# Attention and experts on eight cores: steps of two heads instead of four, with the replicated operands of six of eight groups read back from DRAM

## The chip, the cores and the metric

The kernel runs as one program on all 8 cores of one Trainium2 chip; each core does two of the sixteen sequences, and no core talks to another. The metric is the device time of the slowest core in microseconds (us). The profile shows one execution, on its slowest core.

## The reference

One transformer layer with relative positions and a mixture of experts, batch 16, length 256, width 128, 16 heads of 8 dimensions, all in float32:

```python
q, k, v = w @ Wq.T, w @ Wk.T, w @ Wv.T        # split in 16 heads of 8
rp = sinusoids(2 * 256 - 1, 128) @ Wr.T        # split in 16 heads
AC = einsum('bhid,bhjd->bhij', q + u_bias, k)
BD = rel_shift(einsum('bhid,hjd->bhij', q + v_bias, rp))
x = layernorm(w + softmax((AC + BD) / sqrt(8)) @ v)
gates = softmax(x @ Wg + bg)                   # 8 experts, the best two are kept
x = layernorm(x + sum over the best two of gate * (relu(x @ W1[e] + b1[e]) @ W2[e] + b2[e]))
```

## The kernel before

Each core holds 512 tokens (2 sequences). The attention's scores are made in 16 **steps** (`for s in range(STEPS)`). A head has only 8 dimensions, so several heads, both sequences and the high and low parts of float32 numbers share the 128 rows of one matmul. A **group** is `SH` = 4 neighbouring heads; there are `SG` = 4 groups. The 16 steps are 2 halves of the queries x 4 groups x 2 quarters (`scores_at`, L237). One step makes 4 tiles of 128 x 256 scores (16 queries x 4 heads x 2 sequences each) in two PSUM banks, and two such pairs of banks alternate.

For a group four operands are needed, with the group's 32 rows replicated in the four strips of 32 partitions:

- `keys` (L118): the keys, once as rounded high parts and once as low parts, so that `content(s)` (L390 to L400) takes two matmuls per tile, 8 in a step;
- `table` (L119): the projected relative positions, shifted by one more column in each strip. `relative(s)` (L402 to L422) takes 32 narrow matmuls per step from it;
- `key_rows` (`spread_keys`, L269 to L275): the queries, spread over heads and sequences by a mask. A row of groups serves two steps. The first is made by VectorE (DVE), the others by GpSimd (POOL);
- `rel_rows` (`spread_relative`, L660 to L668): the same for the relative part, by VectorE.

All four come from projections that TensorE (PE) makes directly in replicated form (`project_queries`, `project_keys`, L353 to L365), and the tables of groups 1 to 3 from one projection that ScalarE (ACT) copies in 24 pieces (`copy_tables`, L910 to L918).

What sets the order is the order in which each engine's program is written. In step s:

- PE: `content(s)`, which from step 2 on waits for the exponentials of step s-2, whose banks it overwrites, and for `key_rows_made`; then `turn_probs(s-2)` (8 transposes, L424 to L433); in steps 6, 10 and 14 `value_products` (L435 to L451); then `relative(s)`.
- DVE: `copy_turned(s-2)` (L690), `row_maxima(s)` (L786, one reduction over 1024 columns), and in every second step `spread_relative` for a later row.
- ACT: `copy_turned(s-2)`, `take_exps(s)` (4 exponentials, L952), then `round_weights(s)` (L947 to L950), which rounds one of the 16 expert weight blocks to its high part and waits for that block's load into `raw`.
- POOL: in a loop over the weight blocks k, `spread_keys` of the row k/2 + 1 ahead of every second k (L331 to L336), and in each k the low part of block k (`w_low`, L337 to L340), which waits for `round_weights(k)`.
- SyncE (SP) issues the loads: inputs, tokens, small ones, and then the 16 weight blocks of 256 KB (L298 to L318). ACT issues `wT` and `later`.

After the steps comes the expert part: 64 chunks (`hidden`, `expert_out`) with VectorE, ScalarE and GpSimd splitting the hidden values in high and low parts. It needs the scores of the last step only some chunks in.

## Time and profile before

| | us |
|---|---|
| the two runs shown | 151.53 and 164.7 (median 158.12) |
| the profiled execution, device time | 151.11 |
| its span, slowest core (5) | 149.3 |
| spans of the other cores | 148.7 to 149.3 |
| PE, DVE, ACT, POOL busy in the span | 137.2, 111.4, 99.1, 75.1 |

The span runs from the first to the last instruction on the core; the device time holds 1.8 us more around it. Busy times overlap, so that they say what an engine did and not what it cost; what sets the end is read from the chain that ended last and, for one stage, from the order of starts and ends in the timeline. A name such as `raw` stands for a tile; "idle before" is the time in which the engine waited, and behind it what ended the wait.

### The profile page before, as it was taken

To read this page: it belongs to the slowest core of one execution; us is meant where nothing else is said; L and a number is where in the kernel's file an instruction comes from. 1 tells how busy PE (TensorE), PEld (TensorE's weight loads), DVE (VectorE), ACT (ScalarE), POOL (GpSimd) and SP (SyncE) were. 2 spreads that over 40 slices of the span, in tenths; PEclk is the share of its full clock that TensorE was granted. 3 is DMA by queue.
4 is the path that set the end of the run, shared out by engine and by line. 5 is a ranking of instruction groups with operands and counts; after the bars stand their busy time and mean duration, and the time that the engine had idled before them with its cause. 6 is when DMAs were issued, how large, how long until landed. Compare 5 with 4: busy or idle time off the path is not lost.

```text
span 149.3 us, 5069 instructions; the slowest of 8 cores (148.7 to 149.3 us)
## 1 busy us (share of the span) xinstructions
PE 137.2 (92%) x2088; PEld 121.1 (81%) x2088; DVE 111.4 (75%) x252; ACT 99.1 (66%) x229; POOL 75.1 (50%) x79
## 2 busy tenths in 40 slices
PE   7899789999999999999999959999999998999950
PEld 7365667779978989998899848999989987999930
DVE  0276897678357492767936999998988999999952
ACT  3269978958536666469974766479669765687610
POOL 8000545956083472636441616566676555766630
PEclk9999999999999999999999999999999999999998
DMA  4897001222230220000000000000000000001001
GB/s 116 187 303 258 20 13 59 75 75 70 70 79 0 75 70 4 7 0 4 0 4 4 0 0 4 4 4 0 0 2 4 0 0 0 4 0 38 1 0 35
DMA packets 7335, 5.95 MB, mean 40 GB/s; under 512 B 656, under 2 KB 6032, under 8 KB 7312
## 3 DMA queue, kind: packets, MB, share of 16 engines
q1 hardware_dynamic: 7024, 5.24, 12.3%
q10 hardware_dynamic: 288, 0.39, 1.0%
q8 instruction: 16, 0.26, 0.9%
q14 instruction: 7, 0.06, 0.1%
HBM read 5.37 MB, written 0.26 MB: 38 GB/s over the span
## 4 chain that ended last, share of the span: by engine, by line
PE 57%; DVE 21%; issue 8%; ACT 6%; DMA 4%; POOL 0%; DVEq 0%; SPq 0%; ACTq 0%
PE ps L416 17%; PE ps L399 10%; PE ps L431 9%; DVE h_high L844 6%; PE ps L447 5%; DMA table_sb<-table_in_dram 4%; DVE x_sb L856 4%; ACT table L917 3%; PE ps L595 2%; PE ps L592 2%; PE ps L580 2%; PE ps L579 2%; PE ps L593 2%; PE ps L578 2%; PE ps L355 1%
## 5 line engine op out<-in xcount | busy, mean ns | idle before, releaser
L294 POOL TENSOR_TENSOR h_low<-h_full,h_high 128x256 fp32r<-128x256 f32 x48 | 35.8, 765 | 21.7 <-DVE h_high L844 21.7
L962 ACT ACTIVATE probs<-ps,neg_max 128x256 f32<-128x256 f32 x64 | 25.1, 478 | 19.2 <-DVE neg_max L792 17.6
L1032 ACT ACTIVATE h_full<-ps,small 128x256 f32<-128x256 f32 x64 | 29.0, 476 | 12.6 <-PE ps L580 8.6
L416 PE MATMUL ps<-table,rel_rows 128*32 128x4 f32 (+60 forms) x1024 | 31.9, 275 | 0.0
L416 PEld LDWEIGHTS ps<-table,rel_rows 128*32 128x32 f32 x1024 | 24.9, 110 | 5.8 <-issue 1.8
L792 DVE TENSOR_REDUCE neg_max<-ps 128x4 f32<-128x1024 f32 x15 | 18.3, 1223 | 10.6 <-PE ps L416 10.6
L844 DVE CAST h_high<-h_full 128x256 fp32r<-128x256 f32 x64 | 21.3, 358 | 2.0 <-ACT h_full L1032 1.7
L273 POOL TENSOR_TENSOR key_rows<-q_key,first_in 128x1024 fp32r<-128x1024 f32 x7 | 15.2, 2173 | 12.3 <-DVE q_key L650 12.3
L399 PE MATMUL ps<-keys,key_rows 128*128 128x256 f32 x128 | 19.4, 294 | 0.5 <-issue 0.4
L399 PEld LDWEIGHTS ps<-keys,key_rows 128*128 128x128 f32 x128 | 16.3, 189 | 3.9 <-issue 3.5
L578 PE MATMUL ps<-xh,w1h 128*128 128x256 f32 x64 | 19.2, 300 | 0.0
L339 POOL TENSOR_TENSOR w2l<-raw,w2h 128x512 fp32r<-128x512 f32 x8 | 10.2, 1283 | 17.6 <-ACT w2h L950 17.6
L592 PE MATMUL ps<-h_high,w2h 128*128 128x256 f32 x64 | 18.5, 290 | 0.0
L339 POOL TENSOR_TENSOR w1l<-raw,w1h 128x512 fp32r<-128x512 f32 x8 | 10.5, 1315 | 15.9 <-ACT w1h L950 15.9
L595 PE MATMUL ps<-h_low,w2h 128*128 128x256 f32 x64 | 18.2, 284 | 0.3 <-POOL h_low L294 0.3
L431 PE MATMUL ps<-later,probs 128*128 128x128 f32 x128 | 16.7, 273 | 1.8 <-DVE probsT L695 1.7
L580 PE MATMUL ps<-xh,w1l 128*128 128x256 f32 x64 | 18.0, 282 | 0.0
L579 PE MATMUL ps<-xl,w1h 128*128 128x256 f32 x64 | 18.0, 281 | 0.0
L593 PE MATMUL ps<-h_high,w2l 128*128 128x256 f32 x64 | 17.9, 280 | 0.0
L695 DVE COPY probsT<-ps 128x512 f32<-128x512 f32 x17 | 11.5, 682 | 6.9 <-PE ps L447 5.5
L431 PEld LDWEIGHTS ps<-later,probs 128*128 128x128 f32 x128 | 14.3, 141 | 2.2 <-ACT probs L962 1.9
L667 DVE TENSOR_TENSOR rel_rows<-q_rel,first_in 128x1024 f32<-128x1024 f32 (+3 forms) x9 | 13.6, 1510 | 0.0
(91 smaller groups left out, 237.2 us busy)
## 6 DMA issues: line engine op xcount, KB each, us to landing
raw<-W_dram SPq DMA_DIRECT2D x16, 256.0 KB, 6.3
table_sb<-table_in_dram SPq DMA_DIRECT2D x1, 320.5 KB, 6.4
wT_sb<-wT_dram ACTq DMA_DIRECT2D x1, 256.0 KB, 3.9
wtok_sb<-w_tok_dram SPq DMA_DIRECT2D x1, 256.0 KB, 8.1
out_dram<-out_sb SPq DMA_DIRECT2D x2, 128.0 KB, 2.0
first_in<-queries_in_dram SPq DMA_DIRECT2D x1, 152.0 KB, 3.6
later<-later_in_dram ACTq DMA_DIRECT2D x1, 128.0 KB, 6.6
small<-small_in_dram SPq DMA_DIRECT2D x1, 28.0 KB, 6.2
```

The lines of the kernel that those rows point to most:

```text
L294: return engine.tensor_tensor(h_low[:, n % HBUF, :], h_full[:, n % FBUF, :], h_high[:, n % HBUF, :].bitcast(F32), ALU.subtract)
L399: nc.tensor.matmul(ps[:, bank, cols], rows.rearrange("p i h b -> p (i h b)"), keys[:, sg, k, :], start=k == 0 and t % 2 == 0, stop=False)
L416: last = nc.tensor.matmul(ps[g * STRIP:g * STRIP + n * SR, bank, cols.start + j0:cols.start + j1], lhs, table[:, sg, window:window + j1 - ...
L431: last = nc.tensor.transpose(ps[:, T_BANK + jh, t * P:(t + 1) * P], probs[:, e % 2, t, jh * P:(jh + 1) * P], ident)
L578: nc.tensor.matmul(o, w1h[:, e, part], xh[:, half, :], start=True, stop=False)
L579: nc.tensor.matmul(o, w1h[:, e, part], xl[:, half, :], start=False, stop=False)
L580: nc.tensor.matmul(o, w1l[:, e, part], xh[:, half, :], start=False, stop=True).then_inc(h_done, 1)
L592: nc.tensor.matmul(o, high, h_high[:, m % HBUF, :], start=c == 0, stop=False)
L595: nc.tensor.matmul(o, high, h_low[:, m % HBUF, :], start=False, stop=c == FC - 1).then_inc(h_used, 1)
L844: nc.vector.tensor_copy(h_high[:, n % HBUF, :], h_full[:, n % FBUF, :]).then_inc(h_high_done, 1)
L962: last = nc.scalar.activation(probs[:, s % 2, t, :], ps[:, bank, cols], ACT.Exp, bias=neg_max[:, s % 2, t:t + 1], scale=1.0)
L1032: nc.scalar.activation(h_full[:, n % FBUF, :], ps[:, h_bank(n), 0:PTOK], ACT.Relu, bias=b1_sb[:, n % CHUNKS:n % CHUNKS + 1], scale=1.0).th ...
```

## The change

**What it does.**

- The steps keep their number (16), their 4 tiles and their 128 x 256 shape, but a group is now 2 heads, there are 8 groups, and a step is one half of the queries of one group (`STEP_Q` = 128, `SCORE_STEPS` = 1). A group has 16 rows, which stand 8 times in the 128 partitions: all four products of high and low parts then fit in one matmul, and `content` takes 4 matmuls in a step instead of 8. `relative` keeps 32 matmuls, each 4 columns wider or so.
- Every step has its own `key_rows` (128 x 512, by POOL from step 1 on) and its own `rel_rows` (128 x 544 or 512, by DVE two steps ahead), in 4 slots instead of 2.
- Groups 0 and 1 (`DIRECT` = 2) are projected in replicated form by PE, as before. For groups 2 to 7 the queries, the relative queries, the keys and the tables of all heads are projected once (`project_all`, `project_tables`), copied by ACT and DVE, stored in DRAM, and loaded again with each row replicated. The six groups are loaded in three ranges (`RANGES`: group 2; groups 3 and 4; groups 5 to 7) by SP, with a 4-block load of weights behind the first.
- The three stores of tables are issued by POOL (L447 to L449 of the changed kernel) ahead of its loop; all other stores and loads by SP. Tokens, small inputs and the later weight blocks are issued behind the ranges.
- ACT's 24 narrow table copies go; ACT gets copies of all queries, relative queries, keys and tables instead.

**GpSimd's queue** around the first steps, before. `key_rows` is the spread of queries, `w1l` the low part of a weight block:

```order
L273 TENSOR_TENSOR key_rows<-q_key,first_in 128x1024 [waits q_low]
L339 TENSOR_TENSOR w1l<-raw,w1h 128x512 [waits w_high] x2
L273 TENSOR_TENSOR key_rows<-q_key,first_in 128x1024 [waits scores_done,q_low]
L339 TENSOR_TENSOR w1l<-raw,w1h 128x512 [waits w_high] x2
L273 TENSOR_TENSOR key_rows<-q_key,first_in 128x1024 [waits scores_done,q_low]
```

and the same place of the changed kernel, from the stores of the tables on:

```order
L447 DMA near_dram<-all_tables 128x262 [waits all_tables_copied,gap_zeroed]
L448 DMA near_dram<-all_tables 128x254
L449 DMA far_dram<-all_tables 128x524
L316 ISA
L316 TENSOR_TENSOR key_rows<-q_direct,first_in 128x512 [waits q_low]
L467 TENSOR_TENSOR w1l<-raw,w1h 128x512 [waits w_high]
L316 TENSOR_TENSOR key_rows<-q_key,later 128x512 [waits queries_spread0,later_loaded]
L467 TENSOR_TENSOR w1l<-raw,w1h 128x512 [waits w_high]
L316 TENSOR_TENSOR key_rows<-q_key,later 128x512 [waits queries_spread1]
```

The spread of a row stood behind two low parts and served two steps; it is half as large now, serves one step, and stands behind one low part.

**SyncE's queue** up to the first weight block, before:

```order
L300 DMA first_in<-queries_in_dram 128x304
L301 DMA table_sb<-table_in_dram 128x641
L302 DMA wtok_sb<-w_tok_dram 128x4x128
L303 DMA small<-small_in_dram 128x56
L304 DMA bg_sb<-bg_dram 128x8
L313 DMA raw<-W1_dram 128x512 x8
```

and in the changed kernel, from the last store to the first weight block (ahead of these rows stand four loads of inputs and six stores):

```order
L370 DMA keys_dram<-all_low 128x2x256 [waits all_k_low]
L382 DMA q_key<-queries_dram 64x1x256 [waits queries_stored]
L382 DMA q_key<-queries_dram 64x1x256
L399 DMA q_rel0<-rel_queries_dram0 112x1x272
L401 DMA q_rel0<-rel_queries_dram0 16x272
L387 DMA keys<-keys_dram 64x1x256 [waits keys_stored]
L387 DMA keys<-keys_dram 64x1x256
L392 DMA table<-near_dram 112x1x510 [waits tables_stored]
L393 DMA table<-far_dram 16x510
L367 DMA raw<-W1_dram 128x512 x4
```

The first weight block stood behind five issues that waited for nothing; it stands behind nineteen now, some of which wait for stores to DRAM, the tables' among them.

**The diff**, cut to its core:

```diff
-SG = 4
+SG = 8
+DIRECT = 2
+LATER = SG - DIRECT
+SLOTS = 4
+RANGES = (2, 3), (3, 5), (5, 8)
...
             def _(sp):
                 sp.dma_start(first_in[:], queries_in).then_inc(first_loaded, 16)
+                sp.dma_start(second_in[:], second_in_dram).then_inc(second_loaded, 16)
                 sp.dma_start(table_sb[:], table_in).then_inc(table_loaded, 16)
...
+                def spread_range(n):
+                    a, b = RANGES[n]
+                    some = slice(a - DIRECT, b - DIRECT)
+                    sp.wait_ge(queries_stored, 16 * 5)
+                    for swap in range(2):
+                        rows = slice(swap * HALF, (swap + 1) * HALF)
+                        sp.dma_start(q_key[rows, some].rearrange("p g i -> p (g i)"),
+                                     part_rows(queries_dram[swap:swap + 2], a, b)).then_inc(queries_spread[n], 16)
+                    spread_rel_queries(0, a, b, queries_spread[n])
+                    sp.wait_ge(keys_stored, 16 * 2)
+                    for rows in (slice(0, HALF), slice(HALF, P)):
+                        sp.dma_start(keys[rows, a:b].rearrange("p g i -> p (g i)").bitcast(F32),
+                                     part_rows(keys_dram, a, b)).then_inc(keys_spread[n], 16)
+                    sp.wait_ge(tables_stored, 16 * 3)
+                    for sg in range(a, b):
+                        far = far_dram.rearrange("(d g) i -> d g i", g=SG)[:, sg, PACK - 1:PACK - 1 + TABLE]
+                        sp.dma_start(table[0:SHIFTED, sg], shifted_tables(sg)).then_inc(table_spread[sg - DIRECT], 16)
+                        sp.dma_start(table[SHIFTED:, sg], far).then_inc(table_spread[sg - DIRECT], 16)
...
+                spread_range(0)
+                for k in range(4):
+                    load_weights(k)
+                spread_range(1)
+                spread_range(2)
+                for k in range(4, 6):
+                    load_weights(k)
+                spread_rel_queries(1, DIRECT, SG, rest_spread)
...
             def _(pool):
+                pool.wait_ge(gap_zeroed, 1)
+                pool.wait_ge(all_tables_copied, 2)
+                pool.dma_start(near_dram[:, 0:NEAR - UP], all_tables[:, 0:NEAR - UP]).then_inc(tables_stored, 16)
+                pool.dma_start(near_dram[:, NEAR - UP:], all_tables[:, FAR - UP:]).then_inc(tables_stored, 16)
+                pool.dma_start(far_dram, all_tables[:]).then_inc(tables_stored, 16)
                 for k in range(2 * E):
-                    rows = k // SCORE_STEPS + 1
-                    if k % SCORE_STEPS == 0 and k < STEPS - SCORE_STEPS:
...
+                    rows = k + 1
+                    if rows < STEPS:
...
+                        if DIRECT <= rows < SG:
+                            pool.wait_ge(queries_spread[range_of(rows)], 16 * 4)
+                        if rows >= SLOTS:
+                            pool.wait_ge(scores_done, rows - SLOTS + 1)
+                        spread_keys(nc.gpsimd, rows).then_inc(key_rows_made, 1)
                     pool.wait_ge(w_high, k + 1)
...
                 def content(s):
                     slot, _, sg, first = scores_at(s)
-                    for k in range(2):
...
-                            nc.tensor.matmul(ps[:, bank, cols], rows.rearrange("p i h b -> p (i h b)"),
-                                             keys[:, sg, k, :], start=k == 0 and t % 2 == 0, stop=False)
+                    for t in range(ST):
+                        bank, cols = score_bank(s, t)
+                        rows = key_rows[:, slot, first + t * TI:first + (t + 1) * TI]
+                        nc.tensor.matmul(ps[:, bank, cols], rows.rearrange("p i h b -> p (i h b)"),
+                                         keys[:, sg, :], start=t % 2 == 0, stop=False)
...
                 for s in range(STEPS):
...
                     if s >= 2:
 
                         pe.wait_ge(exp_done, s - 1)
-                    if rows and s % SCORE_STEPS == 0:
-                        pe.wait_ge(rel_rows_made, rows)
-                        pe.wait_ge(key_rows_made, rows)
...
+                    if s:
+                        pe.wait_ge(key_rows_made, s)
+                    if DIRECT <= s < SG:
+                        pe.wait_ge(keys_spread[range_of(s)], 16 * 2)
                     content(s)
...
+                def spread_next(rows):
...
+                    if rows in [a for a, _ in RANGES]:
+                        dve.wait_ge(queries_spread[range_of(rows)], 16 * 4)
...
+                    if 1 <= s < STEPS - LEAD:
+                        spread_next(s + LEAD)
```

## Rows read from the trace of the kernel before

**Rows 1.** Head of the page and its line of busy times.

```profile
span 149.3 us, 5069 instructions; the slowest of 8 cores (148.7 to 149.3 us)
PE 137.2 (92%) x2088; PEld 121.1 (81%) x2088; DVE 111.4 (75%) x252; ACT 99.1 (66%) x229; POOL 75.1 (50%) x79
```

**Rows 2.** Chain that ended last, in order of time: start, us, what.

```profile
19.71 1.19 PE ps L399 x8
...
51.47 1.15 PE ps L399 x8
52.62 0.87 PE ps L431 x8
53.49 1.95 PE ps L416 x56
...
57.46 1.88 PE ps L447 x64
...
80.14 1.05 PE ps L399 x8
```

**Rows 3.** Timeline around step 7: start, us, engine, line, tile, count.

```profile
45.18 1.98 PE L416 MATMUL ps<-table,rel_rows 128*32 128x68 f32 x64
...
47.22 1.23 DVE L792 TENSOR_REDUCE neg_max<-ps 128x4 f32<-128x1024 f32 x1 [0.95 <-PE ps L416]
47.50 1.20 PE L399 MATMUL ps<-keys,key_rows 128*128 128x256 f32 x8
...
48.48 1.57 ACT L962 ACTIVATE probs<-ps,neg_max 128x256 f32<-128x256 f32 x4 [1.35 <-DVE neg_max L792]
...
49.50 1.97 PE L416 MATMUL ps<-table,rel_rows 128*32 128x132 f32 x64
...
49.92 0.63 ACT L950 CAST w1h<-raw 128x512 fp32r<-128x512 f32 x1
...
50.63 1.27 POOL L339 TENSOR_TENSOR w1l<-raw,w1h 128x512 fp32r<-128x512 f32 x1 [2.64 <-ACT w1h L950]
...
51.87 2.02 POOL L273 TENSOR_TENSOR key_rows<-q_key,first_in 128x1024 fp32r<-128x1024 f32 x1
```

**Rows 4.** Groups of lines from 19.7 to 80.1 us.

```profile
L399 PE MATMUL ps<-keys,key_rows 128*128 128x256 f32 x105 | 16.1, 294 | 0.5 <-issue 0.4
...
L477 PE MATMUL ps<-small,xfull 128*128 128x8 f32 x4 | 0.6, 261 | 0.0
```

**Rows 5.** Timeline of the start, the prices of its operations.

```profile
7.65 1.07 PE L373 MATMUL ps<-table_sb 128*32 128x256 f32 x16 [0.91 <-DMA table_sb<-table_in_dram]
...
8.79 0.58 ACT L925 COPY table<-ps 128x510 f32<-128x510 f32 x1 [1.31 <-PE ps L373]
...
14.86 0.73 ACT L902 ACTIVATE q_key<-ps,first_in 128x512 fp32r<-128x512 f32 x1
...
16.42 0.76 DVE L643 TENSOR_SCALAR q_rel<-ps,first_in 128x512 f32<-128x512 f32 x1
```

**Rows 6.** Two stretches' busy times and DMA rate; issues and landings of transfers.

```profile
4.00:8.00 4.00, 3.10 (x36) 1.48 (x39) 1.44 (x4) 1.05 (x3) 0.15 (x1) 1.00 0.81 190
8.00:12.00 4.00, 4.00 (x76) 2.86 (x72) 2.91 (x6) 3.11 (x9) 0.00 (x0) 1.00 1.00 301
...
table_sb<-table_in_dram SPq DMA_DIRECT2D x1, 320.5 KB, 6.4
...
out_dram<-out_sb SPq DMA_DIRECT2D x2, 128.0 KB, 2.0
...
L313 SPq DMA_DIRECT2D raw<-W_dram x16: 367/404/1601, 3.2 to 51.9; - x16
...
DMA to landing us min/median/max: 2.7/6.3/9.0
```

**Rows 7.** Stretches at the end: busy PE, PEld, DVE, ACT, POOL, then PEclk, DMA share, GB/s.

```profile
144.70:148.00 3.30, 0.00 (x0) 0.00 (x0) 1.96 (x9) 0.29 (x1) 0.00 (x0) 1.00 0.01 2
148.00:149.30 1.30, 0.00 (x0) 0.00 (x0) 0.00 (x0) 0.00 (x0) 0.00 (x0) 0.61 0.32 97
```

More of the change, by code:

```diff
@@ L286, in by_dve, with all_columns, shifted_tables @@
             return n % LOW_BY_DVE == 1
+        def all_columns(bank):
+            return ps[:, bank, :].rearrange("p (b i) -> p b i", b=NB)
+        SHIFTED = SD * (PACK - 1)
+        def shifted_tables(sg):
+            rows = near_dram.rearrange("(d g) i -> d g i", g=SG)[:, sg, 0:TABLE]
+            (step, n), last = [list(pair) for pair in rows.ap]
+            return bass.AP(rows.tensor, rows.offset, [[step, n], [1, PACK - 1], last])
         def wait_low(eng, n):
@@ new lines, in project_table @@
+                def project_table(sg):
+                    for up in range(2):
+                        cols = slice(LOW, TABLE) if up else slice(0, LOW)
+                        for part in range(2):
+                            weights = (2 * sg + 1 - part) * SD
+                            for y in range(STRIPS):
+                                first = table_start(up, 2 * y + part)
+                                last = nc.tensor.matmul(ps[y * STRIP:(y + 1) * STRIP, TABLE_BANK, cols],
+                                                        table_sb[:, weights:weights + STRIP],
+                                                        sins[:, first:first + cols.stop - cols.start],
+                                                        start=up == 0 and part == 0, stop=up == 1 and part == 1)
+                    last.then_inc(table_done, 1)
@@ L487, in _ @@
                 project_queries(0)
-                for sg in range(2):
-                    project_keys(sg)
+                project_keys(0)
+                pe.wait_ge(second_loaded, 16)
+                project_all()
                 pe.wait_ge(table_loaded, 16)
-                project_first_table()
+                project_table(0)
                 project_tables()
```

421 lines of the change are left out of this document (253 added, 168 removed).

## The prediction

> **What bounds the kernel now.** I read the page's head first: PE is busy for 92% of the span, the next engine for 75% [rows 1]. An average does not say which stage is bound by what, so the chain that ended last comes next, in order of time. From step 2, whose `content` begins at 19.71 us, to step 15 at 80.14 us it runs through PE alone, and always in the same three pieces: `content` 1.15, the transposes 0.87, `relative` 1.95, then the next `content` at once [rows 2]. That is 3.97 us a step; steps 6, 10 and 14 have the value products of 1.88 us besides. So 60.4 us of the 149.3 are 13 steps of PE's queue, and anything taken from PE there comes off the end, as long as nothing else gets longer than PE. The third view is the timeline around one step, since it shows what else a step has to do and how much of it is hidden [rows 3]. There the reader is to see the course of one weight block behind step 7: `relative` ends at 45.18 + 1.98 = 47.16; DVE's maxima start at 47.22, ACT's exponentials at 48.48, its rounding of the weight block at 49.92, POOL's low part of it at 50.63, and that ends at 51.90, 4.74 us after the scores were done. Behind it, at 51.87, POOL begins the spread of queries (2.02 us). In the kernel before this spread is for a row used from 55.4 us on, so it has room.
>
> **Part 1, `content` with half the matmuls.** 64 matmuls go, 4 per step. The 105 of the stretch keep PE busy for 16.1 us, 0.153 each [rows 4], so 0.61 us per step: 3.97 becomes 3.36. If PE stayed the bound, 13 steps would save 7.9 us. `relative` has the same count of matmuls and some 4 columns more in each pair, which I cost at nothing.
>
> **Part 2, the spread of queries for each step.** This is the part that I think decides. POOL's queue now reads: spread row s, low part of block s-1, spread row s+1, low part of block s, and so on. `content(s)` waits for row s, whose spread stands behind the low part of block s-2. That waits for ACT's rounding of block s-2, and this stands behind the exponentials of step s-2. So there is a loop over two steps in which nothing overlaps: end of `relative(s-2)`, maxima, exponentials, rounding, low part (together 4.74 us, [rows 3]), spread of row s, `content(s)`, transposes, `relative(s)`. The spread of 512 columns does not occur on POOL before; its nearest row is the one of 1024, half of which is 1.01 us [rows 3]. From below it could be 0.9, from above 1.27, POOL's time for 512 columns of two full operands [rows 3]; I take 1.01. With some 0.05 for the signal to PE this is 5.80 us from the end of one `relative` to the next-but-one `content`, and 3.36 us from there to the end of its `relative`: 9.16 us for two steps, 4.58 a step, against 3.97 before. PE would work 6.7 of the 9.16 and idle for the rest. The value products stand in even steps, inside the loop of the even ones, and are not hidden. The small jobs behind odd steps are.
>
> By the Trainium skill, GPSIMD Engine Reference, section Elementwise — side-by-side cycle accounting, a two-input operation costs POOL about 2.6 cycles an element at 1.2 GHz; as an estimate from that page the spread would take 1.11 us and the six turns of the loop 0.6 us more in all. The trace has 1.27 us for one of 512 and 2.02 for the broadcast one of 1024, so the row is taken for the sum.
>
> **Part 3, the start.** Step 2 is the first with operands from DRAM. The inputs needed ahead of it are 213 + 320 + 363 KB by SP and 256 by ACT, where 152, 320 and 256 stood. At 190 to 301 GB/s [rows 6] the second input is there at about 6.8 us and the table's at 8.3. Then, with prices from [rows 5]: PE has `project_all` and, after it, twice the narrow matmuls of 1.07 and the full tables, to 11.7; ACT's 512-column copies (0.73) of the queries end at 8.5, those of the relative queries and keys at 9.9, the tables' last copy at 12.5. POOL then issues three stores, which the trace has no row for. An issue costs SP 0.40 us in the median and 1.6 at most, and a landing between 2.0 (the store of the output) and 9.0 us [rows 6]. I take 1.0 for each issue and 3 us to land: 18.5. SP's two loads of the table and the first weight block follow to 19.4, and the block lands at the least time seen, 2.7 us, at 22.1. Rounding 0.63, low part 1.27, spread 1.01 and signals give `content(2)` at 25.2, against 19.71 before. From below: with POOL's issues at 0.4 and 2 us to land the block would be there at about 19.2, but then the exponentials of step 0 are late. Their maxima now stand on DVE behind seven operations for group 1 and the rest of group 0 (0.35 to 0.76 each, [rows 5]), end at 18.9, the exponentials at 20.5, so `content(2)` is at 23.5. From above: 1.6 us an issue and a landing of 6.3 twice give 33.7. I take 25.2, since the queues are short there, and keep both.
>
> **Part 4, the later ranges and the rest.** The ranges 1 and 2 and six weight blocks are 4.6 MB, issued from 20 us on. Block 4 is the last of them that someone waits for, ACT at about 40.5 us: that needs 225 GB/s, between the 190 and 301 seen [rows 6]. Cover: ACT has some 1.7 us of idle per step in the longer loop. If it goes, at 190 GB/s, the block comes at 44.4 and costs 3.9 us. I take nothing. DVE has 0.69 + 1.23 + about 0.75 us a step and ACT 2.8, both below 4.58. The 24 narrow copies on ACT go; they set the time of step 2 before, and the stores and loads take their place. The expert part is untouched: it has the same instructions, and the end only moves with the end of step 15.
>
> **The sum.** Even steps: `content(14)` at 25.2 + 6 x 9.16 + 2 x 1.88 = 83.9. Then step 14 on PE, 3.36 + 1.88, and the logits 0.6 [rows 4]: `content(15)` at 89.8, against 80.14, +9.7; step 15 itself is 0.6 shorter: +9.1. The idle before `content(2)` is likely to cost clock (below), +0.8 in the mean. The profiled execution took 151.11 us, 1.8 more than its span [rows 1], so 151.1 + 9.9 = 161.0. The two runs shown have a median of 158.12 and lie at 151.53 and 164.7; the sum stands on the profiled execution, which agrees with the lower.
>
> **The rivals.**
>
> A. *The transfers are slower.* Eight cores store and load at once, and a mean of the bounds of part 3 puts `content(2)` at 29.5, with the 3.9 us of part 4 partly on top: +4 to +8, so 165 to 169, say 167. For it: no row shows a store to DRAM under load, and landings of 9.0 us occur [rows 6]. Against it: the queues are nearly empty between 12 and 19 us.
>
> B. *The clock falls more than once.* At the end of the program PE stopped at about 144.7; the granted clock was still 1.00 up to 148.0 and had a mean of 0.61 after it [rows 7], which is the lower level of 1.2 GHz for most of that stretch. PE would idle for 4.6 us before `content(2)` and for about 2.4 in each turn of the loop. One step at the lower level costs up to 3.4 us; with a slow step 2 and one or two others it is 165.
>
> The Trainium skill, TensorE: Matmul & The Clock Gate, section HAM oscillation — how this bites in real kernels, has a matmul loop that waited for transfers of 3 to 5 us in each turn and started each turn cold. By that rule the whole of step 2 would be at 1.2 GHz; the rows at the end agree that idle time brings the clock down.
>
> C. *PE stays the bound, the kernel gets faster.* If ACT's rounding, the low part and the spread (0.63 + 1.27 + 1.01) cost the path less than 0.5 us together, the loop is below 2 x 3.36 and the steps follow PE: `content(15)` at 25.2 + 60.4 - 7.9 - 1.0 for the two projections that leave the stretch = 76.7, and the end at 151.1 - 3.4 - 0.6 = 147.1. It decides where the loop of two steps falls under 6.7 us. For it: in the kernel before the same POOL queue costs PE nothing. Against it: there a spread stands two weight blocks apart and is made for a step further ahead; and the order of POOL's queue leaves no way around.
>
> D. *The loop is real and small:* the start is at its lower bound (23.5) and the steps lose to idle time what they gain, with a loop near 7.9 us. That needs 1.2 us less than the rows give; `content(15)` would be at 80.3 and the end near 151, no change.
>
> **How the numbers follow.** The forecast has 0.60 (161.0, by itself 157.5 to 164), A 0.20 (167), B 0.10 (165), C 0.05 (147), D 0.05 (151). About 2% is what a measurement can tell from no change, here 3 us. Faster by over 2% is C, 0.05; within 2% is D and a little of the forecast's lower tail, 0.06; slower 0.89. The range from 156 to 168 leaves out C, D and the upper part of A.
>
> **What would show it.** In the changed kernel's profile: PE's idle time before `content` put down to POOL `key_rows`, about 2.4 us per two steps, and a period of 4.6 us between the contents from step 4 on; POOL's low part beginning 3.5 us after the scores and the spread right behind it, 1.0 us long; `content(2)` near 25 us, behind the first weight block; 4 matmuls of `content` in 0.6 us; the expert part as long as before. Steps of 3.4 us with PE busy throughout would prove part 2 wrong. A `content(2)` at 23 or 30 us moves the forecast by as much. Waits of PE or DVE for a table or queries beyond step 3 would say that the loads, not the loop, are the bound.

## The result, and the profile after

Over 13 runs of the changed kernel the median is 181.9 us (178.7 to 185.9), beside 164.5 us for 10 runs of the kernel before (151.4 to 164.9). In some executions, though in none of the changed kernel here, part of the cores are granted a clock near 0.8 throughout (in the kernel before they have 162.8 us of span and the others 149), and runs and cores without that are called undisturbed. Undisturbed, the kernel before takes 151.4 to 152.7 us (151.1 to 151.7 in the first group of experiments). For the changed kernel the four runs whose cores agree best are taken, 178.7 to 181.3, with a median of 180.3. The ratio is 1.186, with a 95% interval of 1.173 to 1.199; with all 13 runs it would be 1.20. The prediction was 161.0 us in a range of 156 to 168: the direction is right, the size is not. It forecast 10 us more, and 29 were measured.

The profiled execution took 179.92 us. First the head of its page, with the granted clock in 40 slices. The page is that of core 0, with a span of 177.7 us; all chains and timelines of the changed kernel behind it are those of core 5, whose span is 177.9.

```profile
span 177.7 us, 4990 instructions; the slowest of 8 cores (169.8 to 177.9 us)
...
PE 139.2 (78%) x2024; PEld 121.9 (69%) x2024; DVE 109.4 (62%) x257; ACT 93.0 (52%) x207; POOL 78.0 (44%) x90
...
PEclk9999975569999999999969789969999999999996
```

PE was busy for 92% of a span of 149.3 us [rows 1]; now it is 78% of 177.7. Its busy time went up by 2 us on this core, and by 5 us (142.2) on core 5, although 64 matmuls are gone. DVE, ACT and POOL are busy for a smaller share than before, so no engine became the bound: what grew is the waiting. The cores, which all stood at 148.7 to 149.3 us, now spread from 169.8 to 177.9.

Who ended PE's idle time ahead of `content`, from the summary of that line (us, times):

```profile
  POOL key_rows L316: 19.0, 6
  issue: 3.6, 2
```

Next the chain that ended last, from the start to the first block of weights: start, us, what.

```profile
0.75 5.34 DMA wT_sb<-wT_dram
...
6.23 2.05 PE ps L479 x2
8.27 1.71 PE ps L485 x4
9.98 1.00 PE ps L491 x2
...
11.01 0.70 ACT all_high L1057
...
13.70 5.74 DMA queries_dram<-all_low
...
24.82 0.42 SPq L367
```

Read it from below: SP issues the first weight block at 24.82, after the eight loads of the first range at 0.52 to 1.00 us each. Those waited for the last store of the queries, 5.74 us from issue to landing, and that for ACT's copy, for a first pair of projections that takes 2.05 us where L491's, at the end of them, takes 1.00, and for an input that landed at 6.09. The timeline continues it to step 2:

```profile
30.34 0.62 ACT L1094 CAST w1h<-raw 128x512 fp32r<-128x512 f32 x1 [6.28 <-DMA raw<-W_dram]
...
31.03 1.26 POOL L467 TENSOR_TENSOR w1l<-raw,w1h 128x512 fp32r<-128x512 f32 x1 [11.93 <-ACT w1h L1094]
...
32.25 1.04 POOL L316 TENSOR_TENSOR key_rows<-q_key,later 128x512 fp32r<-128x512 f32 x1
```

The block lands some 5.5 us after its issue, and behind it stand ACT's rounding, POOL's low part and the spread of row 2. `content(2)` begins at 33.39 us, against 19.71 before [rows 2]:

```profile
33.39 1.19 PE L526 MATMUL ps<-keys,key_rows 128*128 128x256 f32 x4 [9.93 <-POOL key_rows L316]
```

The eight cores differ here by 7 us: `content(2)` is at 27.7 us on core 7, and at 34.9 on core 3. On core 7 SP waited at the tables' stores of POOL, the last of which landed at 18.90; the first weight block was issued at 20.13. That is the route that the prediction took, and nearly its times.

Last, the chain around steps 8 to 10, which answers to [rows 2, 3]:

```profile
66.85 0.71 PE ps L526 x4
67.56 1.03 PE ps L558 x8
68.60 3.44 PE ps L543 x60
...
72.06 1.24 DVE neg_max L933
...
73.70 1.19 ACT probs L1106 x3
74.89 0.52 ACT w2h L1094
...
75.47 1.26 POOL w2l L467
76.74 1.01 POOL key_rows L316
...
77.88 0.78 PE ps L526 x4
```

This is the loop over two steps that part 2 of the prediction wrote out, with the same members in the same order. From the end of `relative(8)` at 72.04 to `content(10)` at 77.88 there are 5.84 us; the prediction had 5.80. The six turns have 5.86, 6.40, 6.01, 5.84, 5.89 and 7.08. What differs most in the turn shown is the part on PE: 5.19 us (0.71 + 1.03 + 3.44) where 3.36 were expected. `relative` took 3.44 instead of 1.95. The windows say why: busy time of PE, PEld, DVE, ACT and POOL, then the granted clock, the DMA share and GB/s.

```profile
64.00:68.00 4.00, 2.11 (x30) 1.66 (x19) 3.26 (x4) 2.81 (x7) 2.52 (x3) 1.00 0.22 66
68.00:72.00 4.00, 4.00 (x70) 3.00 (x67) 0.69 (x1) 0.59 (x1) 2.26 (x2) 0.57 0.22 66
```

PE was idle for half of the first stretch, at full clock; in the next it is busy without a break, at 0.57, which is mostly the lower level of 1.2 GHz. The transfers do not matter here, at 66 GB/s.

Not every turn pays this. PE's part, value products left out, is 5.0 to 5.4 us in steps 2, 8, 10 and 14, and in steps 4 and 12 it is 3.54. On each of the eight cores two to four of the seven even steps are slow in this way.

The six turns from `content(2)` to `content(14)` (101.27) take 67.88 us; less two value products of 1.88 that is 10.69 a turn (10.2 to 10.7 over the cores). `content(15)` begins at 108.56, and from there to the end are 69.3 us, as before (149.3 - 80.1 = 69.2). So the miss stands ahead of step 15, and on this core it splits in two: `content(2)` came 8.2 us later than forecast, and the stretch from it to `content(15)` took 75.2 instead of 64.6 us, 10.6 more.

### The profile page after: what moved, and what is told of

Its sections match the earlier page's. It is cut to its first block, busy times and chain, and to the rows that moved or that the text cites. A ratio compares the mean times of both kernels' runs of the same rounds, so it can differ in the third digit from the quotient of the medians.

```text
span 177.7 us, 4990 instructions; the slowest of 8 cores (169.8 to 177.9 us)
## 1 busy us (share of the span) xinstructions
PE 139.2 (78%) x2024; PEld 121.9 (69%) x2024; DVE 109.4 (62%) x257; ACT 93.0 (52%) x207; POOL 78.0 (44%) x90
## 4 chain that ended last, share of the span: by engine, by line
PE 36%; DVE 15%; issue 15%; DMA 12%; POOL 9%; ACT 5%; SPq 5%; DVEq 0%; POOLq 0%; ACTq 0%
PE ps L543 7%; DMA keys_dram<-all_low 6%; POOL key_rows L316 5%; PE ps L558 5%; DVE h_high L984 4%; DMA q_rel<-rel_queries_dram 4%; POOL w1l L467 4%; ACT probs L1106 4%; PE ps L574 3%; DMA wT_sb<-wT_dram 3%; DVE neg_max L933 3%; PE ps L526 3%; PE ps L716 3%; DVE x_sb L996 3%; PE ps L713 3%
## 5 line engine op out<-in xcount | busy, mean ns | idle before, releaser
L349 POOL TENSOR_TENSOR h_low<-h_full,h_high 128x256 fp32r<-128x256 f32 x48 | 36.0, 770 | 22.6 <-DVE h_high L984 22.6
L1106 ACT ACTIVATE probs<-ps,neg_max 128x256 f32<-128x256 f32 x64 | 25.1, 475 | 25.9 <-DVE neg_max L933 23.8
L543 PE MATMUL ps<-table,rel_rows 128*32 128x8 f32 (+42 forms) x1024 | 34.0, 285 | 0.1
L526 PE MATMUL ps<-keys,key_rows 128*128 128x256 f32 x64 | 12.6, 323 | 26.7 <-POOL key_rows L316 17.4
L543 PEld LDWEIGHTS ps<-table,rel_rows 128*32 128x32 f32 x1024 | 26.8, 113 | 7.2 <-issue 3.2
L526 PEld LDWEIGHTS ps<-keys,key_rows 128*128 128x128 f32 x64 | 9.4, 205 | 29.2 <-ACT probs L1106 21.9
L467 POOL TENSOR_TENSOR w1l<-raw,w1h 128x512 fp32r<-128x512 f32 x8 | 10.2, 1273 | 33.9 <-ACT w1h L1094 33.9
L558 PE MATMUL ps<-later,probs 128*128 128x128 f32 x128 | 19.3, 301 | 2.2 <-DVE probsT L836 2.2
L699 PE MATMUL ps<-xh,w1h 128*128 128x256 f32 x64 | 19.8, 309 | 0.0
L558 PEld LDWEIGHTS ps<-later,probs 128*128 128x128 f32 x128 | 16.5, 155 | 2.4 <-ACT probs L1106 2.4
L802 DVE TENSOR_TENSOR rel_rows<-q_rel,later 128x544 f32<-128x544 f32 (+1 forms) x12 | 9.3, 771 | 13.9 <-DMA q_rel<-rel_queries_dram 13.9
L1083 ACT COPY probsT<-ps 128x512 f32<-128x512 f32 x15 | 9.0, 597 | 14.9 <-PE ps L574 8.9
```

What stands on the lines that cost most here:

```text
L349: return engine.tensor_tensor(h_low[:, n % HBUF, :], h_full[:, n % FBUF, :], h_high[:, n % HBUF, :].bitcast(F32), ALU.subtract)
L467: nc.gpsimd.tensor_tensor(low[:, e, :], raw[:, k % RAW, :], high[:, e, :].bitcast(F32), ALU.subtract).then_inc(w_low, 1)
L526: nc.tensor.matmul(ps[:, bank, cols], rows.rearrange("p i h b -> p (i h b)"), keys[:, sg, :], start=t % 2 == 0, stop=False)
L543: last = nc.tensor.matmul(ps[g * STRIP:g * STRIP + n * SR, bank, cols.start + j0:cols.start + j1], lhs, table[:, sg, window:window + j1 - ...
L558: last = nc.tensor.transpose(ps[:, T_BANK + jh, t * P:(t + 1) * P], probs[:, e % 2, t, jh * P:(jh + 1) * P], ident)
L699: nc.tensor.matmul(o, w1h[:, e, part], xh[:, half, :], start=True, stop=False)
```

## The experiments

The theory after the result: the loop through POOL's queue is real, and most of the loss; what was mis-sized is its price, since PE's idle time lowers the clock of its own part, and the start. Its rivals: the loads alone bind (rival A), or the clock alone (rival B). They ran in three groups, each on a chip of its own and beside runs of the kernel before on that chip. Starts of steps are those of the slowest core of one execution, and the cores of one execution differ by several us, so that a difference of 1 or 2 us between two such starts says little.

### The loop undone, the weights moved, and both

The first edit moves each spread one place up in POOL's queue, ahead of a low part that it stood behind:

```diff
                 for k in range(2 * E):
-                    rows = k + 1
-                    if rows < STEPS:
+                    for rows in ((1, 2) if k == 0 else (k + 2,)):
+                        if rows >= STEPS:
+                            continue
```

> The changed kernel with GpSimd's queue in another order: the spread of row k+2 stands ahead of the low part of block k instead of behind it; nothing else. Theory LOOP (the round trip of two steps through maxima, exponentials, rounding, low part and spread holds PE back, and PE's idle time in it lowers the clock besides): steps 8 to 15 follow PE at 3.4 us, content(2) no longer waits for the first weight block and comes at about 27 us, steps 3 to 7 wait for the ranges instead; about 156 us (152 to 161). Rival LOADS (the transfers to and from DRAM set the time of the steps): 172 us or more, the idle time before content goes over to waits for DMA.

Measured: 168.3 us (167.8 to 170.4), ratio 1.112 with 1.108 to 1.115; 12 us less than the changed kernel, and 12 more than the loop theory gave. Both are explained by one chain, of the core that ended last:

```profile
35.72 11.30 DMA keys<-keys_dram
...
65.86 0.87 PE ps L558 x8
66.73 1.95 PE ps L543 x58
68.68 0.67 PE ps L526 x4
```

From step 8 on a step takes 3.5 us and consists of PE alone, as before the change, but for a wait of 1.5 us in step 13, and `relative` is at 1.95 again. In these steps the loop is gone, and its clock cost with it. But in the first half PE waits for the loads: `content(2)` for 2.7 us, `content(3)` for 5.5 and `content(5)` for 0.4, all for keys, and one of these landed 11.30 us after its issue. `relative` still takes 2.58 and 2.28 us in steps 2 and 3, around those waits. In the changed kernel the loop was slower than the loads and had hidden them. Part 4 of the prediction named that cover, then took the loads as hidden; it is right for the changed kernel and wrong for one without the loop.

The second edit puts four weight blocks right behind the inputs, ahead of all stores:

```diff
                 sp.dma_start(later[:], later_in).then_inc(later_loaded, 16)
+                for k in range(4):
+                    load_weights(k)
...
                 spread_range(0)
-                for k in range(4):
-                    load_weights(k)
                 spread_range(1)
```

> The changed kernel with the first four weight blocks issued right behind the inputs instead of behind the first range; nothing else. Theory LOOP: the wait of ACT for the first block goes (it had it at 30.3 us), content(2) comes at about 27 us instead of 33.4, the period of two steps stays above 9.2 us: about 174 us (171 to 177). Rival LOADS: the ranges come about 3.5 us earlier, for 1 MB less stands ahead of them, and the steps move by that alone in each range: 176 us or more, with a period of two steps that follows the landings.

Measured: 179.6 us (178.2 to 180.8), ratio 1.186 with 1.177 to 1.195, the rival's side. `content(2)` came 7.0 us earlier, at 26.35, and the end did not. ACT waits at the next block, whose issue still stands behind the ranges:

```profile
48.65 0.62 ACT L1094 CAST w1h<-raw 128x512 fp32r<-128x512 f32 x1 [3.65 <-DMA raw<-W_dram]
```

and `content(8)` is at 65.87, one microsecond earlier than in the changed kernel. From `content(2)` to `content(8)` this kernel takes 39.5 us where the changed one takes 33.5, and this wait is 3.65 of the 6 us; slow steps and a spread that waited for its queries make up others, and were not priced one by one. On two other cores, which do not wait there, `content(15)` is at 97.4 and 100.3, but the time is that of the slowest. An early start is worth little while the next block is late, for the loop hands each delay of ACT on to PE.

The third kernel has both edits:

> Both edits of the two runs before this one. Theory LOOP: nothing but the loads of the ranges is late any more, content(3) waits for its range to about 33 us, steps 8 to 15 follow PE: about 152 us (148 to 157), within 2% of the kernel before. Rival LOADS: 168 us or more.

Measured: 165.5 us (164.3 to 166.1), ratio 1.092 with 1.086 to 1.098. It lies closer to the rival, since it still pays for loads, here a landing of 9.6 us:

```profile
34.61 9.57 DMA keys<-keys_dram
...
44.32 0.71 PE ps L526 x4
```

### The clock kept up

56 matmuls on operands that are there, with results that `content` overwrites, stand ahead of `content(2)`, and 14 ahead of each later even one:

```diff
                         pe.wait_ge(exp_done, s - 1)
+                    if s >= 2 and s % 2 == 0:
+                        for _ in range(56 if s == 2 else 14):
+                            nc.tensor.matmul(ps[:, S_BANK + (s % 2) * 2, 0:L], keys[:, 0, 0:P], keys[:, 0, :],
+                                             start=True, stop=True)
```

> The changed kernel with matmuls added that compute nothing: 56 ahead of content(2) and 14 ahead of each later even step's content, of 128 x 256 into the score banks that content overwrites next, once the exponentials have left them. They fill PE's idle time in the loop and leave the loop as it is. Theory CLOCK (some 9 us of the steps are PE at 1.2 GHz after its idle time): the granted clock stays at 1.00 through the steps, and the time falls by 7 to 10 us, to about 171. Rival (the clock costs little, since PE is not the bound in the loop): within 2 us of the changed kernel, 180.

Measured: 178.8 us (177.3 to 180.1), ratio 1.176 with 1.170 to 1.181, mean clocks of 0.96 to 0.99 where the profiled execution of the changed kernel has 0.92 to 0.94. By the number the rival is right: 1.5 us. By its parts it is not so simple. From `content(8)` to `content(14)`, where no load matters, the profile has 30.9 us instead of 34.4. From `content(2)` to `content(8)` it has 36.3 instead of 33.5. So on these two cores the clock costs 3.5 us in three turns; in the mean of all eight cores the three turns take 31.1 us instead of 32.5, 1.3 less. In the first half the loads take the room that the faster steps leave.

### The loads taken away

Here the loads of the ranges are left out, and groups 2 to 7 are worked out from operands of groups 0 and 1. Stores, and the order on POOL, are those of the changed kernel:

```diff
+            sg = sg % DIRECT
...
-                spread_range(0)
                 for k in range(4):
                     load_weights(k)
-                spread_range(1)
-                spread_range(2)
```

> The changed kernel without the loads from DRAM: the three ranges and the rest of the relative queries are not loaded, and groups 2 to 7 are worked out from the operands of groups 0 and 1 (so the scores of six groups are those of other heads); stores, projections, queues' order and all else stay, the first weight block is issued behind the stores. Theory LOADS AND LOOP (what e1 to e3 left, some 14 us above the kernel before, is the loads, and the loop comes on top): content(2) at about 26 us, period of two steps 9.2 us or more; about 164 us (160 to 168). Rival (in the changed kernel the loads are hidden behind the loop, so taking them away gives little): 174 us or more.

Measured: 176.6 us (175.7 to 178.0). That is the rival's side: all the loads together cost the changed kernel some 4 us, and a loop with nothing to load is much dearer than 9.16 us. `content(2)` is at 29.3, and a turn from `content(8)` to `content(14)` takes 11.3 us (35.87 less 1.88, by three), with 15 GB/s of transfers in the mean between 60 and 100 us. Over the cores the three turns take 32.5 to 36.7 us, 34.3 in the mean. The windows show PE's clock drop in one stretch and come back in the next:

```profile
36.00:40.00 4.00, 1.99 (x65) 1.33 (x64) 2.95 (x4) 3.06 (x8) 2.01 (x2) 1.00 0.01 4
40.00:44.00 4.00, 3.49 (x40) 3.03 (x44) 1.50 (x2) 1.97 (x5) 2.75 (x3) 0.57 0.24 71
44.00:48.00 4.00, 4.00 (x84) 3.44 (x79) 2.11 (x4) 1.27 (x5) 0.00 (x0) 1.00 0.22 64
```

The same kernel with the two edits of the third experiment:

> The same without the loads from DRAM, and with both edits of e3 (GpSimd's spread ahead of the low part, first weight blocks early). Theory LOADS: every step from 2 on takes 3.4 us with PE busy throughout at a clock of 1.00; about 149 us (147 to 151), a little below the kernel before. Rival (the longer start and other waits of the new steps cost the rest): 155 us or more.

The two undisturbed runs took 152.2 and 153.4 us; the undisturbed cores of the others had spans of 146 to 151. That is the loop theory's side, if 3 us above its number. PE's waits ahead of all 64 matmuls of `content` shrink from the 22.6 us of the changed kernel to one of the start (on an undisturbed core of the profiled execution):

```profile
  ACT probs L1096: 1.2, 1
```

So without loads the loop (with the late weights) costs 24 us, 176.6 against 152.8. And 152.8 is still 1.5 us more than the kernel before, with 4 matmuls fewer in each step and no loads: the longer start takes back what `content` gives. The median core has a span of 147 us, 2 below the 149 of before, and the slowest of a run 150 to 151.5; the time is that of the slowest.

The filler of the fourth kernel in the one without loads:

> The kernel of e5 (no loads from DRAM, groups 2 to 7 worked out from the operands of groups 0 and 1, GpSimd's queue as in the changed kernel) with the added matmuls of e4 in PE's idle time. In e5 each turn of the loop took some 11.2 us, with PE at 1.2 GHz for part of it. Theory CLOCK (the loop itself is the 9.2 us of the prediction, and the rest of a turn is the clock): turns of 9.2 to 9.5 us, clock above 0.98, about 165 us (162 to 168). Rival (the added matmuls give back what the clock costs, or something else makes the turns long): 173 us or more.

Measured: 172.4 us (172.3 to 173.7), just under the rival's 173 and far from the theory's 165, with clocks of 0.97 to 1.00. A turn is 9.98 us, (94.41 - 62.60 - 1.88) / 3, on all eight cores alike, instead of 11.33 on the slowest core without the filler and 10.8 in the mean of its cores: the clock is 0.8 us of a turn in the mean, and 1.35 on that core. That still is not 9.16, and the chain shows the rest:

```profile
64.21 1.99 PE ps L541 x58
...
66.22 1.24 DVE neg_max L931
...
69.63 1.29 POOL w2l L465
70.93 1.64 POOL key_rows L317
```

The spread takes 1.64 us there, and 1.01 in the turn of the changed kernel shown above. The prediction's upper bound for it, 1.27, is too low. The timelines of both show what it depends on, the spread of relative queries that VectorE begins at the same moment:

```profile
70.86 0.68 DVE L800 TENSOR_TENSOR rel_rows<-q_rel,first_in 128x512 f32<-128x512 f32 x1
70.88 1.68 POOL L317 TENSOR_TENSOR key_rows<-q_direct,first_in 128x512 fp32r<-128x512 f32 x1
```

```profile
76.70 1.04 POOL L316 TENSOR_TENSOR key_rows<-q_key,later 128x512 fp32r<-128x512 f32 x1
76.71 1.57 DVE L802 TENSOR_TENSOR rel_rows<-q_rel,later 128x512 f32<-128x512 f32 x1
```

The one that starts first keeps its time, and the other takes 1.6 to 1.7 us. On the slowest core it is so in every pair of the two that start 0.01 to 0.06 us apart, in the changed kernel, in both kernels with filler and in the one without loads. A turn of the loop is 0.5 to 0.6 us longer where VectorE is first.

### The transfers alone

A kernel that does nothing but the transfers on all eight cores: the weight blocks, then the loads of the tables, the relative queries and the queries, each kind by itself.

> Transfers alone, no arithmetic: on all eight cores SP issues the stores and the replicated loads one after the other, each waited for, then 8 weight blocks, 8 table loads, 6 loads of relative queries and 6 of queries in one go each. Theory RATE (the replicated loads run slower per byte than the weight blocks, because a row of 1 to 3 KB goes out 7 times or starts off a boundary): weight blocks near 300 GB/s, the table's and the relative queries' loads at 200 or less. Rival (all transfers run at one rate, and the landings in the kernel are long by the queue alone): all within 15% of the weight blocks.

Four stretches of it, roughly those of one kind each: POOL's busy time, the clock, the DMA share and GB/s.

```profile
60.00:70.00 10.00, 0.00 (x0) 1.00 0.61 168
70.00:80.00 10.00, 0.00 (x0) 1.00 0.79 182
80.00:90.00 10.00, 0.00 (x0) 1.00 0.75 200
90.00:104.00 14.00, 0.00 (x0) 1.00 0.62 117
```

Eight weight blocks took 12.5 us from the first issue to the last landing, 168 GB/s; eight loads of tables 165, six of relative queries 198, and six of queries, which fill 64 partitions each, 121. Neither side holds: the weight blocks are far from 300, and the kinds are not within 15% of each other. So it is not the replicated pattern as such that is slow; in this one run only the loads to half of the partitions fall behind the weight blocks, and the keys, for which PE waited, are loaded in that form. These rates contain the time of issue and the last landing. With more in flight more was moved: between 28 and 52 us the changed kernel itself has 312, 250, 201, 123, 221 and 290 GB/s in stretches of 4 us, 233 in the mean, as much as the 225 that part 4 needed. And a store of 256 KB, one at a time on all eight cores, landed in 2.6 us, not in 5.7.

### Six weight blocks ahead

The third kernel with six blocks instead of four ahead of the stores, against ACT's wait for block 4:

```diff
-                for k in range(4):
+                for k in range(6):
                     load_weights(k)
...
-                for k in range(4, 6):
-                    load_weights(k)
```

> The kernel of e3 with six instead of four weight blocks issued behind the inputs. Theory LOADS: ACT's wait for block 4 (3.3 us in e3, to 48.6 us) goes; the ranges are as late as before, so about 163 us (161 to 165). Rival (that wait is hidden behind the ranges' own): 165.5, no change.

Seven of the ten runs have no core at the low clock: six lie at 163.2 to 165.4, around 164.3, and one at 167.0. That is about 1 us below the third kernel, on another chip, and hardly apart from it. Keys are what is waited for again, after a store that is late too:

```profile
15.89 7.67 DMA keys_dram<-all_low
...
35.86 8.03 DMA keys<-keys_dram
```

It is the fastest version of the changed kernel that was run, and still 13 us above the kernel before. Against the 152.8 without loads it says what loads cost once the loop is gone: 11.5 us.

### The loop built into the kernel before

The sharpest test of the mechanism needs nothing of the change. In the kernel before one line is moved, so that the spread stands behind the low part of the same block instead of ahead of it:

```diff
-                        spread_keys(nc.gpsimd, rows, 0, P).then_inc(key_rows_made, 1)
                     pool.wait_ge(w_high, k + 1)
...
+                    if k % SCORE_STEPS == 0 and k < STEPS - SCORE_STEPS:
+                        spread_keys(nc.gpsimd, rows, 0, P).then_inc(key_rows_made, 1)
```

> The kernel before with one line moved: GpSimd makes the spread of a row behind the low part of the weight block with which it stood in front. Theory LOOP: that alone shuts the loop in the kernel before as well (scores, 4.74 us to the end of the low part, a spread of 2.0 us, then two steps' first half), 10.8 us for two steps instead of 7.9, six times, and 3 us at the start: about 171 us (167 to 177), with PE's idle time ahead of content on GpSimd and a clock below 1.00. Rival (GpSimd's place in the queue does not matter in the kernel before, where PE is the bound): 151 to 154 us.

None of the six runs (185.7 to 187.2 us) was undisturbed. Their undisturbed cores, 22 in all, have spans of 171.6 to 179.5 us, 176 in the median, where the kernel before has 149.1: 27 us more. That is on the side of the theory, and at the upper end of what it gave. The instructions are the same; the loop shows in the chain of such a core (2) of the profiled execution:

```profile
55.95 1.24 DVE neg_max L793
...
57.21 1.57 ACT probs L963 x4
58.78 0.52 ACT w1h L951
...
59.46 1.27 POOL w1l L338
60.73 1.98 POOL key_rows L273
...
62.84 1.19 PE ps L400 x8
```

The next even step of this core begins 10.92 us later, and a turn of 10.8 was expected:

```profile
73.76 1.19 PE L400 MATMUL ps<-keys,key_rows 128*128 128x256 f32 x8 [2.98 <-ACT probs L963]
```

From the end of `relative` to the next even `content` all eight cores have 6.95 to 7.13 us in each turn but the first (8.3). `content(2)` is 3.1 us later than before, and 3 were expected. Core 3, the other undisturbed one of this execution, has two more steps at a low clock and ends 2.1 us later.

One line in POOL's queue, with not one instruction more, costs as much as the whole change: over all its runs and cores the changed kernel has a median span of 174.6 us, 25 more than before, beside these 27.

### The times side by side

Times are the medians of undisturbed runs (of the last, spans of undisturbed cores); starts of `content` are from the slowest core of the profiled execution of each, and in the last two rows from an undisturbed core (4 and 2).

| kernel | us | content(2) | content(15) |
|---|---|---|---|
| before | 151.3 | 19.7 | 80.1 |
| changed | 180.3 | 33.4 | 108.6 |
| spread moved up | 168.3 | 25.9 | 96.0 |
| weights early | 179.6 | 26.4 | 107.8 |
| both | 165.5 | 26.5 | 93.3 |
| both, six blocks early | 164.3 | 27.5 | 93.0 |
| filler | 178.8 | 32.0 | 104.9 |
| no loads | 176.6 | 29.3 | 105.6 |
| no loads, filler | 172.4 | 31.2 | 100.1 |
| no loads, both edits | 152.8 | 22.0 | 77.1 |
| before, spread moved down | 171.6 to 179.5 (spans) | 22.8 | 103.5 |

## Why the prediction missed, step by step

**Part 1, `content` with half the matmuls: right.** The kernels without the loop run steps of about 3.5 us where the prediction had 3.36. In its reading of the kernel before, three pieces a step and the value products make 57.3 of the 60.4 us; the other 3 are small jobs of PE, which the sum took as hidden but for the logits.

**Part 2, the loop: the mechanism is right, its price is not.** The members and their order are those of the chain, and the part off PE took 5.84 and 5.89 us in the turns shown where 5.80 stood. Two edits show that it is the loop: moved up by one place the spread frees 12 us, and in the kernel before the same line moved down costs more than 20. The step that failed is "3.36 us from there to the end of its `relative`: 9.16 us for two steps". It took PE's own part at full clock. Measured are 10.69 us a turn. Of the 1.5 us on top, 1.1 stand in PE's part: at full clock it is 3.5 us and not 3.36, in steps 2, 8 and 10 it is 5.0 to 5.4, and step 6 has 4.4, 0.7 of it a wait. The other 0.4 stand off PE, above all 0.6 us in the turn from step 4, with a wait of 0.4 for block 4, and 1.3 in the turn from step 12. There ACT began the exponentials 0.8 us late, behind the root of the normalisation, and VectorE was first in the two spreads. So the small jobs behind odd steps, which the prediction called hidden, were not hidden once. Over six turns that is 9.2 us, and the last even step took 7.29 us instead of 5.84: together the 10.6. The clock is about 7 us of them.

The other cores say the same with smaller numbers. Without a slow step the six turns have 20.9 us on PE, value products left out (the kernel without loads and with filler, all cores); the changed kernel has 24.4 to 27.0. So the clock, with a short wait inside step 6 on some cores, costs 3.5 to 6.1 us in six turns, and the loop off PE has 36.0 to 37.1 us where 34.8 were forecast.

The prediction did see this. Rival B had the idle time, 2.4 us in each turn, and the price of one step at the lower level, but the sum itself took 0.8 for everything. B's "a slow step 2 and one or two others" is close to what came: two to four slow steps a core, each 1.3 to 3.0 us longer. It belonged into the sum. The rule that the prediction cited beside it, of the Trainium skill, TensorE: Matmul & The Clock Gate, section HAM oscillation — how this bites in real kernels, has each turn start cold after its wait. The trace agrees in part: after waits of 1.9 and 2.4 us steps 8 and 10 had a stretch at 0.57 and one at 0.80, and after 1.8 us ahead of step 12 the clock stayed at 1.00.

**Part 3, the start: failed, by 8.2 us.** The members were right: inputs, projections, copies, stores, SP's loads, the first block. The path between them and two sizes were not, on the cores that set the time. The prediction sent the path through POOL's stores of the tables, landed at 18.5, and let only two loads follow; the loads of queries and keys ahead of them counted as done by then. On core 5 SP stood until 19.44 at the queries' last store, and then issued all eight loads of the range, 5.36 us. So the first block was issued at 24.82 rather than about 19.4, which is 5.4 of the 8.2 us. Behind it, "the block lands at the least time seen, 2.7 us" gave way to 5.5 us, the other 2.8. Ahead of it "3 us to land" for a store became 5.74 for the queries' last store and 4.4 to 5.2 for POOL's three; and the copies of the queries ended at 11.70 instead of 8.5. POOL's issues at 0.54 to 0.71 us were less than the 1.0 taken, and on this core they were not what the first block waited for.

The least landing time was chosen "since the queues are short there". They were not: SP issued seven stores, 1.6 MB by their sizes, within 3.5 us, and at the 231 to 252 GB/s of the stretches from 12 to 20 us that alone is an estimated 6 to 7 us of moving. One store at a time, on eight cores as well, landed in 2.6. The upper bound of this part, 33.7, is about where the slowest cores came out, three of them above it; the range of the sum did not reach to it. That it fits is luck in part, since it was made of other pieces (1.6 us an issue, and a landing of 6.3 twice).

The Trainium skill, DMA: Bandwidth & Descriptors, section Anatomy of one DMA — SWDGE (gpsimd) path, puts a transfer issued by GpSimd at about 2.0 us and its bytes at 436 GB/s, 2.6 us for a block of 256 KB as an estimate from that page. For a single store issued by SP the run of transfers agrees, with 2.6 us. In the changed kernel the same size took 5.74 us as a store and about 5.5 as a load, with others in flight: there such a formula was a lower bound, as the row of 2.7 us was.

**Part 4, the loads: right for the changed kernel, for a reason that was named as a cover.** Taking the loads out gains 4 us there, and all of that stands before `content(2)`, 4.1 us earlier. Without the loop they cost 11.5. Block 4 came at 51.5 us on core 5 and not at 40.5, and ACT waited only 0.4 us for it, since the loop had made ACT late too. The rate was not the reason: from 28 to 52 us the DMA moved 233 GB/s in the mean, 225 were needed. Ranges 1 and 2 began to be issued at 26.7 us and not at 20, with four weight blocks still on their way.

**The rivals.** A and B were priced as ways in which it could go instead of the forecast, 167 and 165. Both came true at once, on top of it, and with larger sizes. Simply adding their surpluses, 6 and 4, would have given 171. Of the 9 us that remain, some 2 are A's, whose start was 8.2 us late, and some 2 are B's, with 7 us of clock on core 5 where the sum and B together had 4.8. The rest neither had: 2.3 us off PE in the turns, PE's steps at 3.5 instead of 3.36, and the end, which was no shorter. A's 29.5 for `content(2)` is the mean of 25.2 and 33.7; the mean of the two bounds of part 3 would be 28.6. C, that PE stays the bound, and D fell: they need a loop that the chain does not show.

**What is open.** The cores of the changed kernel end 8 us apart, 169.8 to 177.9, with the same instructions. Their traces put most of it at the start: `content(2)` is at 27.7 to 34.9 us, and `content(15)` at 100.4 to 108.6. Why stores and loads land so differently from core to core was not found, nor why one core has two slow steps and another four. Nor was it settled why single loads of keys take 8 to 11 us to land inside the kernel.

## What to carry to other kernels

In an in-order queue count the lead of an instruction in steps, not in instructions: the spread for step s stood behind the low part that step s-3 lets through, and stands behind that of step s-2 now, though it is still in its place between two low parts. If an instruction stands behind work that waits for the step before, the two close a loop, and nothing in the busy shares shows it; write the loop out from the order of the queue, and its part off PE comes out within a tenth of a microsecond in most turns. Idle time that a loop puts on PE can be paid twice, as idle time and as a lower clock in what follows, here in two to four of seven even steps. And rivals that can hold together are to be added, not only weighed against each other.

## What the runs showed of the hardware

- In the kernel without loads PE was idle for 2.0 us of a stretch of 4 us, was granted 0.57 in the next and 1.00 in the one behind it, with 4 to 71 GB/s of transfers. The changed kernel has the same, 1.9 us idle and then 0.57.
- The spreads of POOL (1.04 us) and VectorE (0.68 us) slow each other down when they start together: the one that is first, if only by 0.01 us, keeps its time, and the other takes 1.6 to 1.7 us.
- The first full-array projections of the start took 2.05 us for two matmuls; the same line took 1.02 for two at 15.06 us.
- Landings: 5.7 us for a store of 256 KB amid other stores, 2.6 for one alone on each of eight cores; single loads of keys 8.0 to 11.3 us.
- Loads to 64 partitions moved 121 GB/s, the others 165 to 198, each kind by itself.
- SP needs 0.52 to 0.61 us to issue most loads of replicated rows, against 0.42 for a weight block.
